# Convolution on TensorE, layer norm's short operations on GpSimd, and new orders in a fusion block

### Which function is being tuned?

```python
def tok(x, conv_w, conv_b, wq, bq, wk, bk, wv, bv, wo, bo):          # x: 16 x 1 x 96 x 96
    feat = lax.conv_general_dilated(x, conv_w, window_strides=(2, 2), padding='VALID', ...)   # conv_w: 4 x 1 x 2 x 2
    qfeat = (feat + conv_b[None, :, None, None]).reshape(B, 144, 64)
    Q, K, V = qfeat @ wq.T + bq, qfeat @ wk.T + bk, qfeat @ wv.T + bv
    scores = softmax(Q @ K.T / sqrt(64))
    return scores @ V @ wo.T + bo

def attn(x, ...):                                  # positional and content streams, mixed by two gates
    combined = gates[..., 0:1] * pos_retrieved + gates[..., 1:2] * content_retrieved
    normed = layernorm(combined) * ln_g + ln_b
    return x + normed @ Wo + bo

def ffn(x, Wg, bg, W1, b1, W2, b2):                # 8 experts, hidden width 256
    top_w, top_i = top_k(x @ Wg + bg, 2)
    top_w = softmax(top_w)
    w_dense = sum(one_hot(top_i, 8) * top_w[..., None], axis=1)
    return sum(w_dense[:, e:e+1] * (gelu(x @ W1[e] + b1[e]) @ W2[e] + b2[e]) for e in range(8))

h = concatenate([tok(x, ...), txt], axis=1)        # 16 x 272 x 64
h = h + attn(layernorm(h), ...)
h = h + ffn(layernorm(h), ...)
```

### What was edited?

The convolution becomes matmuls: one-row-per-tap copies of the image are laid out with the two horizontal taps on the two halves of the partitions, VectorE builds eight weight tiles (identity times a tap, stacked), and TensorE adds the vertical taps in PSUM; VectorE then adds the bias for four sets of two pairs. The image comes in eight loads instead of four. GpSimd computes the variance of a layer norm from the `bn_stats` output, in five small operations before the power. The routing weights are computed as the sum of the two one-hot rows plus their difference times the tanh, and the factor 0.5 goes into a copy on ScalarE. All orders and PSUM banks are new (`PLAN`, `BANKS`, `CLOSING`), `spare` among them.

```diff
-PAIR_SETS = [(0, 2), (2, 5), (5, 8)]
+PAIR_SETS = [(0, 2), (2, 4), (4, 6), (6, 8)]
...
 PLAN = {
     "pe": order("""
-qk:0 qk:1 spare:3 scores:0 scores:1 qk:2 qk:3 val:0 probs_t:0 val:1 qk:4 scores:2 mix:0 val:2 qk:5 val:3 val:4
...
+conv:0 conv:1 conv:2 qk:0 qk:1 qk:2 scores:0 conv:3 scores:1 scores:2 val:0 val:1 probs_t:0 val:2 bias_t:0
...
     "dve": order("""
-taps:0 taps:1 taps:2 taps:3 qkv:0 qkv:1 taps:4 scores:0 taps:5 scores:1 taps:6 qkv:2 probs_n:0 qkv:3 taps:7
...
+tap_w:0 gate_w:0 base:0 conv:0 conv:1 conv:2 qkv:0 qkv:1 qkv:2 scores:0 conv:3 scores:1 scores:2 probs_n:0
...
     "act": order("""
-tap0:0 fold_t:0 tap0:1 keys:0 keys:1 tap0:2 fold:0 exps:0 exps:1 keys:2 keys:3 probs_t:0 val:0 val:1 keys:4
...
+fold_t:0 fold:0 base:0 keys:0 keys:1 ln2_w:0 keys:2 exps:0 exps:1 val:0 val:1 probs_t:0 bias_t:0 exps:2 keys:3
...
             def root(kind, g):
-                pool.wait_ge(var_ok[kind], g + 1)
-                pool.tensor_tensor(rstd[:, kind, g % 2, 0:nb(g)], vare[:, kind, g % 2, 0:nb(g)],
-                                   minus_half[:, 0:nb(g)], ALU.pow).then_inc(rstd_ok[kind], 1)
+                n = nb(g)
+                st = stat[:, kind, g % 2, 0:n, :]
+                pool.wait_ge(stat_ok[kind], g + 1)
+                mv = mvar[:, kind, g % 2, 0:n]
+                pool.tensor_tensor(mv, st[:, :, 2], st[:, :, 5], ALU.add)
+                link(pool.tensor_tensor(mdif[:, 0:n], st[:, :, 1], st[:, :, 4], ALU.subtract))
+                link(pool.tensor_tensor(mdif[:, 0:n], mdif[:, 0:n], mdif[:, 0:n], ALU.mult))
+                link(pool.tensor_scalar(mdif[:, 0:n], mdif[:, 0:n], 16.0, 64 * EPS, ALU.mult, ALU.add))
+                link(pool.tensor_tensor(mv, mv, mdif[:, 0:n], ALU.add))
+                pool.tensor_tensor(rstd[:, kind, g % 2, 0:n], mv, minus_half[:, 0:n], ALU.pow)\
+                    .then_inc(rstd_ok[kind], 1)
...
-                if stage == "tap0":
-                    a, b = PAIR_SETS[i]
...
-                    for c in range(CH):
-                        act.activation(feat[:, a:b, c, :], pix[:, 0, a:b, :], ACT.Identity,
-                                       scale=col("conv_w", 4 * c), bias=col("conv_b", c)).then_inc(S["tap0"], 1)
...
-                for c in range(CH):
...
-                    o = feat[:, a:b, c, :]
-                    dve.scalar_tensor_tensor(out=o, in0=pix[:, tap, a:b, :], scalar=col("conv_w", 4 * c + tap), in1=o,
-                                             op0=ALU.mult, op1=ALU.add).then_inc(S["conv"], 1)
...
             def moments(kind, g, src):
...
-                total = msum[:, kind, g % 2, 0:n]
-                dve.tensor_tensor(total, st[:, :, 1], st[:, :, 4], ALU.add)
-                dve.scalar_tensor_tensor(out=mvar[:, 0:n], in0=st[:, :, 2], scalar=64 * EPS, in1=st[:, :, 5],
-                                         op0=ALU.add, op1=ALU.add)
-                link(dve.tensor_tensor(mdif[:, 0:n], st[:, :, 1], st[:, :, 4], ALU.subtract))
-                link(dve.scalar_tensor_tensor(out=msq[:, 0:n], in0=mdif[:, 0:n], scalar=16.0, in1=mdif[:, 0:n],
-                                              op0=ALU.mult, op1=ALU.mult))
-                dve.tensor_tensor(vare[:, kind, g % 2, 0:n], mvar[:, 0:n], msq[:, 0:n], ALU.add)\
-                    .then_inc(var_ok[kind], 1)
+                ins.then_inc(stat_ok[kind], 1)
+                if kind != 1:
+                    dve.wait_ge(stat_ok[kind], g + 1)
+                    link(dve.tensor_tensor(msum[:, kind, g % 2, 0:n], st[:, :, 1], st[:, :, 4], ALU.add))
...
+                elif stage == "tap_w":
...
+                    for x in range(2):
+                        r = slice(64 * x, 64 * x + 64)
+                        dve.tensor_tensor(tap_w[r, :, :], ident[r, r].unsqueeze(1).to_broadcast([64, 2 * CH, 64]),
...
+                elif stage == "conv":
+                    a, b = PAIR_SETS[i]
+                    dve.wait_ge(S["conv_mm"], i + 1)
+                    bias = cols[:, COL["conv_b"][0]:COL["conv_b"][0] + CH]
+                    dve.tensor_tensor(feat[:, a:b, :, :].rearrange("p b c s -> p c b s"),
...
                 elif stage == "route_t":
...
-                    dve.tensor_scalar(share[:, 0, 0:n], tl[:, i, 0:n], 0.5, 0.5, ALU.mult, ALU.add)
-                    link(dve.tensor_scalar(share[:, 1, 0:n], tl[:, i, 0:n], -0.5, 0.5, ALU.mult, ALU.add))
-                    dve.tensor_tensor(k1[:, i % 2, 0:n, :], k1[:, i % 2, 0:n, :], spread(share[:, 0, 0:n], n, 8), ALU.mult)
-                    link(dve.tensor_tensor(k2[:, i % 2, 0:n, :], k2[:, i % 2, 0:n, :], spread(share[:, 1, 0:n], n, 8), ALU.mult))
+                    link(dve.tensor_tensor(ku[:, i % 2, 0:n, :], ku[:, i % 2, 0:n, :], spread(tl[:, i, 0:n], n, 8), ALU.mult))
...
+                elif stage == "conv":
+                    a, b = PAIR_SETS[i]
+                    n = PATCH * (b - a)
...
+                    for c in range(CH):
+                        for dy in range(2):
+                            for h in range(2):
+                                ins = pe.matmul(ps[64 * h:64 * h + 64, bank("conv", i), n * c:n * c + n], tap_w[:, 2 * c + dy, :],
+                                                pix[:, 2 * h + dy, a:b, :].rearrange("p b s -> p (b s)"),
+                                                start=(dy == 0), stop=(dy == 1))
```

More of the change, by code:

```diff
@@ L84 @@
 BANKS = {
+    "conv": [(0,), (1,), (2,), (3,)],
     "ln2_w": [(4,)],
[L86 to L102, removed]
@@ L116 @@
-    "finish": [(3,), (5,), (0,), (1,), (0,)],
+    "qk": [(3, 0), (1, 4), (5, 2), (0, 1), (4, 5), (4, 2), (3, 0), (2, 6)],
+    "val": [(2,), (3,), (2,), (0,), (1,), (3,), (2,), (3,)],
+    "scores": [(0,), (4,), (6,), (0,), (5,), (4,), (0,), (6,)],
+    "mix": [(3,), (4,), (6,), (2,), (1,), (4,), (5,), (0,)],
+    "h0_t": [(4,), (2,), (4,), (3,), (0,)],
+    "xn_t": [(7, 4), (2, 3), (1, 4), (3, 4), (1, 2)],
+    "mix_gate": [(4,), (3,), (4,), (4,), (4,)],
+    "gate_z": [(2,), (5,), (2,), (4,), (2,)],
@@ new lines @@
+    "hidden": [(0,), (0,), (2,), (2,), (6,), (6,), (0,), (6,)],
+    "values": [(4,), (3,), (4,), (0,), (0,), (3,), (2,), (3,)],
+    "content": [(7,), (2,), (2,), (4,), (5,), (5,), (2,), (5,)],
+    "phases": [(0,), (0,), (2,), (2,), (6,), (6,), (0,), (6,)],
+    "memory": [(2,), (6,), (0,), (1,), (4,), (6,), (6,), (4,)],
+    "recall": [(5,), (2,), (0,), (6,), (2,), (4,), (5,), (2,)],
+    "combine": [(2, 3), (0, 1), (1, 5), (1, 4), (2, 0)],
+    "norm_s": [(5,), (0,), (1,), (1,), (0,)],
+    "attn_out": [(1,), (0,), (0,), (1,), (0,)],
@@ new lines @@
+    "xn2_t": [(4, 5), (4, 5), (5, 7), (1, 4), (0, 1)],
+    "route": [(1,), (5,), (0,), (2,), (7,)],
+    "logit_t": [(1,), (0,), (1,), (3,), (4,)],
+    "weights_t": [(5,), (7,), (0,), (0,), (4,)],
+    "bias_t": [(3,)],
+    "expert": [(4,), (4,), (2,), (2,), (6,), (2,), (6,), (2,), (6,), (2,), (6,), (2,), (6,), (6,), (4,), (2,), (4,),
[4 rows of a table added]
+    "expert_out": [(4,), (5,), (1,), (0,), (2,), (3,), (6,), (0,), (2,), (3,), (0,), (3,), (0,), (3,), (4,), (1,),
+        (0,), (2,), (3,), (6,), (7,), (6,), (5,), (0,), (1,), (4,), (5,), (4,), (5,), (2,), (3,), (2,), (3,), (2,),
+        (0,), (2,), (6,), (7,), (6,), (7,)],
@@ L117 @@
+    "finish": [(1,), (2,), (0,), (1,), (6,)],
 }
@@ L121 @@
 FOLD_BANK = 0
-CLOSING = (2, 3, 4)
-PIX_LOADS = [16 * (1 + (a < NP // 2 < b)) for a, b in PAIR_SETS]
+CLOSING = (6, 0, 1)
 def bank(stage, i, k=0):
@@ L142 @@
[L142 to L156, removed]
@@ new lines @@
+probs_t:1 mix:0 qk:3 val:3 val:4 val:5 mix:1 val:6 scores:3 h0_t:0 val:7 probs_t:2 ln2_w:0 spare:3 qk:4 mix:2
+probs_t:3 xn_t:0 scores:4 mix:3 values:0 hidden:0 h0_t:1 content:0 mix_gate:0 spare:2 gate_z:0 phases:0
+probs_t:4 qk:5 qk:6 mix:4 qk:7 scores:5 scores:6 spare:2 memory:0 scores:7 spare:3 xn_t:1 probs_t:5 content:1
+probs_t:6 values:1 content:2 mix:5 mix_gate:1 mix:6 h0_t:2 hidden:1 h0_t:3 recall:0 phases:1 probs_t:7 hidden:2
+values:2 gate_z:1 mix:7 phases:2 memory:1 h0_t:4 spare:3 memory:2 recall:1 spare:1 combine:0 recall:2 xn_t:2
@@ new lines @@
+spare:2 norm_s:0 mix_gate:2 values:3 hidden:3 attn_out:0 content:3 phases:3 content:4 hidden:4 values:4 gate_z:2
+phases:4 xn_t:3 memory:3 values:5 mix_gate:3 content:5 hidden:5 gate_z:3 phases:5 memory:4 xn_t:4 recall:3
+hidden:6 content:6 hidden:7 phases:6 xn2_t:0 recall:4 combine:1 phases:7 expert:0 values:6 values:7 memory:5
+norm_s:1 route:0 mix_gate:4 content:7 logit_t:0 attn_out:1 recall:5 gate_z:4 memory:6 expert:1 expert:2
+expert_out:0 recall:6 expert:3 expert:4 combine:2 expert:5 expert:6 expert:7 expert:8 norm_s:2 weights_t:0
@@ new lines @@
+expert:9 expert:10 expert_out:1 attn_out:2 expert:11 expert:12 expert_out:2 expert_out:3 expert_out:4
+expert_out:5 xn2_t:1 expert:13 combine:3 route:1 expert_out:6 logit_t:1 xn2_t:2 norm_s:3 expert:14 expert:15
+attn_out:3 expert:16 expert:17 expert_out:7 weights_t:1 expert:18 expert_out:8 expert:19 expert:20 expert:21
```

(107 more changed lines are left out.)

111 lines of the change are left out of this document (36 added, 75 removed), and 8 rows, old and new, of the table BANKS.

### What does the profiler show before the change?

The page is one execution under the profiler, slowest core; times in us unless marked ns, Lnnn a source line. Parts: engine busy times, 40 slices in busy tenths (PEclk is TensorE's granted clock), DMA queues, the critical chain, the costliest instruction groups (busy, mean ns, idle before and its releaser), DMA issues.

```text
span 247.8 us, 4637 instructions
## 1 busy us (share of the span) xinstructions
PE 231.9 (94%) x1549; PEld 131.4 (53%) x1549; DVE 162.5 (66%) x489; ACT 148.7 (60%) x300; POOL 99.2 (40%) x95
## 2 busy tenths in 40 slices
PE   7888699799999999999988999999899999999994
PEld 5566577476777775554433533543433445544442
DVE  2999457974899989999999792758123463113123
ACT  4879867872785857254545907493752745753650
POOL 4000253755662329345865344424227043143231
PEclk9999889756999999999999999999999999999999
DMA  7580000000000000019000932940910025700001
GB/s 191 137 292 24 0 0 3 0 3 0 4 1 0 3 3 0 3 39 220 1 3 13 244 89 62 229 89 4 219 37 0 0 46 123 178 4 16 16 3 32
DMA packets 15239, 14.42 MB, mean 58 GB/s; under 512 B 8528, under 2 KB 13680, under 8 KB 15088
## 3 DMA queue, kind: packets, MB, share of 16 engines
q1 hardware_dynamic: 14240, 13.56, 22.2%
q10 hardware_dynamic: 976, 0.57, 0.8%
HBM read 12.87 MB, written 1.25 MB: 57 GB/s over the span
## 4 chain that ended last, share of the span: by engine, by line
PE 68%; DVE 17%; ACT 7%; issue 6%; POOL 1%; POOLq 0%; DVEq 0%; ACTq 0%
PE ps L1265 21%; PE ps L1278 19%; ACT arena L596 3%; PE ps L1159 3%; PE ps L1136 3%; PE ps L1011 2%; PE ps L1170 2%; PE ps L1120 2%; PE ps L1198 2%; PE ps L1148 2%; DVE scaled L974 2%; DVE y L866 2%; DVE negmax L826 1%; DVE arena L735 1%; PE ps L1093 1%
## 5 line engine op out<-in xcount | busy, mean ns | idle before, releaser
L708 ACT ACTIVATE arena<-ps,cols 128x768 f32<-128x768 f32 (+1 forms) x80 | 73.5, 990 | 30.7 <-PE ps L1265 26.4
L1265 PE MATMUL ps<-xt,w 64*128 64x384 f32 (+1 forms) x320 | 66.2, 544 | 0.2 <-DVE mem L888 0.2
L1278 PE MATMUL ps<-arena,w 128*64 128x384 f32 (+1 forms) x320 | 62.1, 534 | 0.6 <-DVE scaled L974 0.6
L534 POOL TENSOR_TENSOR acc<-acc,scaled 128x384 f32<-128x384 f32 (+1 forms) x34 | 39.3, 1156 | 55.4 <-DVE scaled L974 54.5
L974 DVE SCALAR_TENSOR_TENSOR scaled<-ps,b_col,wide 128x384 f32<-128x384 f32 (+1 forms) x34 | 22.6, 670 | 47.5 <-PE ps L1278 47.5
L495 POOL TENSOR_TENSOR rstd<-vare,minus_half 128x6 f32<-128x6 f32 (+1 forms) x15 | 24.8, 1652 | 47.0 <-DVE vare L770 46.8
L1265 PEld LDWEIGHTS ps<-xt,w 64*128 64x128 f32 x320 | 28.9, 186 | 26.3 <-issue 10.8
L1278 PEld LDWEIGHTS ps<-arena,w 128*64 128x64 f32 x320 | 21.5, 136 | 37.0 <-issue 29.2
L522 POOL TENSOR_TENSOR cum<-cum,turn_n 128x544 f32<-128x544 f32 x8 | 10.9, 1360 | 11.2 <-DVE cum L870 11.2
L596 ACT ACTIVATE arena<-ps,negmax 72x144 f32<-72x144 f32 x32 | 11.7, 375 | 1.8 <-DVE negmax L826 1.6
L735 DVE SCALAR_TENSOR_TENSOR arena<-arena,cols 128x108 f32<-128x108 f32 (+1 forms) x36 | 9.0, 311 | 4.9 <-ACT arena L561 4.8
(11 more groups left out here) (167 smaller groups left out, 375.4 us busy)
## 6 DMA issues: line engine op xcount, KB each, us to landing
wide<-rows_of SPq DMA_DIRECT2D x24, 192.0 KB, 4.4
wide<-rows_of SPq DMA_DIRECT2D x16, 256.0 KB, 5.5
w<-in_w SPq DMA_DIRECT2D x1, 1024.0 KB, 5.3
h0s<-in_txt SPq DMA_DIRECT2D x1, 512.0 KB, 5.3
w<-in_w SPq DMA_DIRECT2D x1, 512.0 KB, 6.1
out<-res SPq DMA_DIRECT2D x4, 128.0 KB, 3.4
out<-res SPq DMA_DIRECT2D x5, 96.0 KB, 2.0
arena<-in_x_a SPq DMA_DIRECT2D x2, 144.0 KB, 3.7
```

The costliest lines, as they stand in the source:

```text
L534: pool.tensor_tensor(acc[:, g % 2, 0:128 * GW[g]], acc[:, g % 2, 0:128 * GW[g]], scaled[:, i % 2, 0:128 * GW[g]], ALU.add).then_inc(S["acc ...
L708: act.activation(hidden_e[:, i % HIDDEN, 0:2 * n].rearrange("p (h t) -> p h t", h=2), ps[:, b:b + 2, 0:n], ACT.Gelu, bias=col("b1", 2 * e ...
L1265: ins = pe.matmul(ps[:, bank("expert", i) + h, 0:n], w1[r, c:c + 128], xt[r, GC[g]:GC[g] + n], start=True, stop=True)
L1278: ins = pe.matmul(ps[64 * h:64 * h + 64, bank("expert_out", i), 0:n], w2[:, 2 * (i % E) + j, :], hidden_e[:, (2 * i + j) % HIDDEN, n * h:n ...
```

### How long did it take before?

| | before |
|---|---|
| times of three executions | 246.21, 244.91, 246.34 us |
| the profiled execution: its span from first to last instruction | 247.8 us |
| mean granted TensorE clock | 0.966 |
| TensorE busy | 231.9 us (94%) |
| VectorE busy | 162.5 us (66%), 489 instructions |
| ScalarE busy | 148.7 us (60%), 300 instructions |
| GpSimd busy | 99.2 us (40%), 95 instructions |
| chain that ended last | TensorE 68%, VectorE 17%, ScalarE 7%, issue 6%, GpSimd 1% |

### What was expected?

TensorE was taken to bound the kernel almost throughout, but unevenly. From 246.2 us, −2 in front, −2 in the middle and −2 from the clock gave about 240 to 242; predicted 241.5 us, 8 times in 10 between 234 and 249.

### Did it help?

The edit cost 4.4% of the run time.

| | before | after |
|---|---|---|
| median (lowest to highest) | 246.28 us (244.91 to 246.36) | 257.47 us (254.58 to 257.73) |
| profiled execution: span | 247.8 us | 255.9 us (its time: 257.73 us) |
| mean granted TensorE clock | 0.966 | 0.980 |

The change made the kernel slower: the ratio is 1.044, with a 95% interval of 1.037 to 1.051. I had forecast 241.5 us. Every median from here on leaves out the executions that lie more than 1.5% above the fastest of their kernel, all of them at a lower granted clock than it.

The account below looks back on a forecast made before the run.

Parts of the forecast that it names:

- the sum in front: Ahead of the expert part: later start (+4 us) against freed ScalarE and VectorE and no more waits for taps (−6): −2 us.
- The middle: Middle of the kernel: VectorE relieved by about 9 us, of which TensorE shows at most 3 to 4 us idle: −2 us.
- my terms: VectorE: convolution steps some 11 us off, layer norm operations about 9 us off, PSUM additions and weight builds perhaps 3.5 us back.
- The clock: Slow stretch at 0.57 of full clock, costing 5 us; denser work early may avoid part of it: −2 us.
- GpSimd's chain: Five chained small operations before each power, estimated at 0.3 us each: a norm comes about 0.7 us later than by VectorE.
- My rival sentence: Convolution delays attention 5 us, GpSimd's norm chain delays first expert groups 1 to 2 us each, low clock stays: near 251 us; slower 0.21.

### Why was the prediction wrong?

The forecast was 241.5 us; the change took 257.47 us against 246.28 us, 1.044 times as long.

**The main cause.** TensorE bounds this kernel, and the change relieved two other engines at TensorE's expense. At full clock, with the longest waits of TensorE filled by matmuls on constants in both kernels, the kernel before takes 244.5 us and the kernel after 253.3 us; of the 8.4 us between their profiled spans 7.4 us are TensorE's own busy time (227.4 and 234.8 us), and 1.0 us its idle time. 4.4 us of it are the 128 records of the convolution. Unfilled executions at equal clock say the same: at a granted clock of 0.993 the kernel after took 254.58 us, the kernel before, at 0.992 or 0.993, 246.0 to 246.4 us. In steps, at full clock: the convolution alone, in the old orders, adds 3.7 us (244.5 to 248.2 us), the layer norm on GpSimd and the routing 2.8 us (to 251.0 us), the new orders 2.3 us (to 253.3 us). The clock adds the remaining 2.4 us of the measured 11.2 us: filling the waits took 4.2 us off the kernel after and 1.8 us off the kernel before.

**The step that failed: the sum in front.** I set the freed ScalarE and VectorE (−6 us) against a later start (+4 us) and called the rest a gain. The later start came, as the first query projection moved from 7.66 to 12.04 us; the gain did not. Taken alone, in the old orders, the convolution on TensorE takes 248.2 us where the kernel before at the same clock takes 244.5 us (with its waits filled; 244.9 us in an execution without): +3.7 us, most of the 4.9 us of TensorE that the convolution has there. The freed time of the other engines bought about 1 us at best, though I had written myself that TensorE bounds the kernel almost throughout. I had even priced the new matmuls at 9 us, twice too high, and still entered them as a delay of 4 us to be won back, where they are work of the engine that bounds and stay in the sum.

**The middle.** I expected 2 us from relieving VectorE of the norm's small operations. VectorE's busy time fell by 11.1 us in all, where my terms add up to 16.5 us (11 and 9 off, 3.5 back), and no run shows a gain from it: with these operations put back on VectorE the kernel after took 252.4 us at full clock, against 253.0 and 253.3 us with them on GpSimd.

**The clock.** I expected denser early work to avoid part of the slow stretch at 50 us (−2 us), which I priced at 5 us from the profile. The 246.2 us that I started from can hold little of that stretch: the profiled execution, with clock 0.966, stands for about 249.6 us, executions of 246.0 to 246.4 us have 0.992 or 0.993, and the one at 0.999 took 244.94 us. So there was some 1.3 us to win. The mechanism itself is borne out: with the convolution alone six of ten executions had a clock of 0.999 or 1.000, against one of 20 of the kernel before, and in its trace the slow stretch was gone. This gain hides part of the convolution's cost, which is why that kernel looks level with the kernel before (1.006). But the new orders opened another hole. The first softmax now comes behind the positional base and a table load on ScalarE, TensorE waits 2.64 us at 17.7 us, and its clock is at half, the lower of its two levels, from 20.3 to 30.6 us. The Trainium skill (TensorE: Matmul & The Clock Gate, "What's actually happening") says that the clock is low by default and activity releases it; the traces agree, with 0.52 of the full clock from 20 to 30 us behind this wait and 1.00 once it was filled.

**GpSimd's chain.** I took it to make a norm 0.7 us later, at 0.3 us for each of five small operations, for which I had no row. At the first group of the kernel after, the root comes 3.7 us after the statistics, at the first of the kernel before 2.4 us: 1.3 us later, with the five operations taking 2.2 us. With the old orders it was felt: adding norm and routing to the convolution cost 2.8 us (248.2 to 251.0 us), and in the profiled executions TensorE waited 2.1 us more for normalised rows. With the new orders it hardly was: the short operations put back on VectorE gave less than 1 us at full clock.

**The orders.** I gave them no term at all. They hide GpSimd's chain, and pay for it, 2.3 us on balance. They hold 32 records of matmuls on constants in their stage lists, not 22 (1.3 us more busy in the profiled executions). They also take stages of single pairs more often, where the old ones took two pairs in a row. A piece of the chain of the kernel before (start us, us, what), the hidden layer of two pairs together and then of one pair in the kernel after:

```profile
67.86 1.01 PE ps L1120 x8
```

```profile
59.89 0.66 PE ps L1144 x4
```

Two pairs in a row cost 0.51 us each, one by itself 0.66 us. Over the whole kernel, at full clock, the hidden layer's matmuls are busy (us, mean ns), with the old orders (kernel before, filled) and with the new (kernel after, filled):

```profile
L1120 PE MATMUL ps<-xt,kq 64*128 64x272 f32 x32 | 4.7, 412 | 0.0
```

```profile
L1144 PE MATMUL ps<-xt,kq 64*128 64x272 f32 x32 | 5.8, 441 | 0.0
```

Together with the values and the phases, the two like it, that is 14.6 us against 16.8 us, 2.2 of the 3 us of TensorE's time that the convolution leaves unexplained. With all operations changed but the old orders kept the three took 14.7 us, so it comes with the orders; that the single pairs are the reason stays argued. The nine table loads of ScalarE (1.28 us each; 2% of the chain) stay open too: five loads instead of nine took 267.9 us, because the moved stages made TensorE wait nearly 4 us twice. The Trainium skill (ScalarE: Activation LUTs, "What ACT_TABLE_LOAD costs") puts a load at about 1283 ns, and with its drain a whole switch at about 2.66 us. The trace agrees on the load, each at 1283 ns, and not on the switch: the load at 15.68 us begins 0.03 us behind the activation before it, and the next begins 0.01 us after its end. What a load costs this kernel was not measured.

My rival sentence, with 251 us, named the convolution's delay, the norm chain and the low clock; it had the right side, and I gave that side 0.21.

### What carries over to other kernels?

Before moving work between engines, ask which engine ends the waits in that stretch, and enter what it gets at its full price; what others lose is worth only the idle time that they end on it. Compare kernels at the same granted clock, and look up the clock of the profiled execution before pricing anything from it: a kept clock can hide what real work costs, so that a costly change looks free, and filling a single wait of 2.6 us of TensorE gave this kernel 4.2 us back. New orders are a term of their own in the sum, to be priced from the first long wait that they create.

### What did the runs show of the hardware?

- Matmuls on constants in three waits made the kernel before faster (244.5 against 246.4 us). Its four filled executions lie between 244.38 and 244.55 us; the seven unfilled ones beside them range from 244.94 us at a granted clock of 0.999 to 251.13 us at 0.959, so the clock had been most of the spread.
- The convolution's matmuls, 64 columns of weights and 72 of data, in pairs that write the two halves of the partitions, passed at 0.033 us per record in the chain of the kernel after (96 in 3.17 us), less than half of the 0.073 us of the recall matmuls, which have up to 272 columns.
- Small operations on GpSimd vary: the subtraction `mdif<-stat` on 128 x 6 or 128 x 8 elements took 0.20 to 0.76 us in 15 cases, with a median of 0.21 us, where VectorE needed 0.17 us for such an operation.
